# Variance of the channels from diagonals of small TensorE products

**Trace summary.** One profiled execution on the slowest core, in us unless ns is written; L12 is line 12 of the kernel. 1 busy time (PEld: TensorE's weight loads), 2 busy tenths in 40 slices (PEclk: granted clock), 3 DMA queues, 4 the chain that ended last, 5 costly groups with the idle time before them and its releaser, 6 DMA issues.

```text
span 3469.1 us, 230151 instructions
## 1 busy us (share of the span) xinstructions
PE 2899.2 (84%) x98637; PEld 2044.2 (59%) x98637; DVE 2506.5 (72%) x4292; ACT 1131.8 (33%) x2796; POOL 1105.0 (32%) x1460
## 2 busy tenths in 40 slices
PE   6888888888888450665799999999999999999998
PEld 3555555555555450222577777777777777777776
DVE  4777777777777328555577777777777777777777
ACT  1222222222222230000344444444444444444444
POOL 4666666666665105554011111111111111111111
PEclk8999999999999765998799999999999999999999
DMA  7999999999999870997588888888888888888887
GB/s 231 324 327 330 329 324 331 328 322 331 331 329 308 136 101 31 346 355 236 193 300 302 300 302 303 301 301 301 301 301 302 301 301 301 302 300 303 302 300 275
DMA packets 630224, 1001.28 MB, mean 289 GB/s; under 512 B 103712, under 2 KB 464176, under 8 KB 630192
## 3 DMA queue, kind: packets, MB, share of 16 engines
q1 hardware_dynamic: 528816, 912.44, 79.8%
q10 hardware_dynamic: 101376, 88.39, 8.9%
HBM read 639.40 MB, written 361.28 MB: 288 GB/s over the span
## 4 chain that ended last, share of the span: by engine, by line
PE 51%; ACT 14%; issue 13%; ACTq 10%; DMA 7%; DVE 4%; SPq 1%; DVEq 0%; POOL 0%; POOLq 0%
PE bank L598 15%; ACT reg L650 13%; PE bank L589 11%; ACTq L658 6%; PE bank L425 6%; DMA reg<-xh_d 5%; PE bank L436 5%; PE bank L444 4%; PE bank L458 3%; PE bank L569 2%; PE bank L530 1%; PE bank L507 1%; ACT xh L650 1%; DVE reg L870 1%; PE bank L467 1%
## 5 line engine op out<-in xcount | busy, mean ns | idle before, releaser
L650 ACT ACTIVATE reg<-bank 128x512 f32<-128x512 f32 (+2 forms) x1568 | 792.8, 539 | 973.1 <-PE bank L598 945.2
L1063 DVE STREAM_TRANSPOSE reg<-bank 128x256 f32<-128x256 f32 x2048 | 738.8, 418 | 340.0 <-PE bank L615 340.0
L773 POOL TENSOR_TENSOR reg<-reg 128x512 f32<-128x512 f32 x512 | 686.0, 1340 | 431.8 <-PE bank L436 400.7
L1067 DVE SCALAR_TENSOR_TENSOR reg<-reg,m,xht 128x1024 f32<-128x1024 f32 x512 | 657.8, 1285 | 72.1 <-DVE reg L1063 38.2
L598 PE MATMUL bank<-tab,reg 64*128 64x256 f32 x4096 | 695.7, 406 | 0.6 <-DVE reg L1063 0.3
L826 POOL TENSOR_TENSOR reg<-reg,tab 128x64 f32<-128x64 f32 x512 | 165.6, 324 | 1553.3 <-ACT reg L650 827.7
L858 DVE TENSOR_TENSOR reg<-reg 128x512 f32<-128x512 f32 x512 | 529.1, 1034 | 35.4 <-DVE gmask L876 18.9
L615 PE MATMUL bank<-reg 32*32 32x128 f32 x32768 | 548.0, 279 | 1.7 <-DVE reg L1063 1.7
L615 PEld LDWEIGHTS bank<-reg 32*32 32x32 f32 x32768 | 371.9, 103 | 210.3 <-issue 171.7
L589 PE MATMUL bank<-tab,reg 64*128 64x64 f32 x8704 | 444.9, 236 | 45.8 <-ACT reg L650 45.7
L598 PEld LDWEIGHTS bank<-tab,reg 64*128 64x128 f32 x4096 | 460.9, 188 | 28.8 <-issue 1.5
(11 more groups left out here) (126 smaller groups left out, 1759.7 us busy)
## 6 DMA issues: line engine op xcount, KB each, us to landing
reg<-in_x_dram SPq DMA_DIRECT2D x256, 1024.0 KB, 8.4
reg<-in_x_dram SPq DMA_DIRECT2D x512, 512.0 KB, 3.9
out_dram<-reg SPq DMA_DIRECT2D x512, 512.0 KB, 2.9
xh_d<-xh ACTq DMA_DIRECT2D x128, 512.0 KB, 7.1
reg<-xh_d SPq DMA_DIRECT2D x128, 512.0 KB, 5.9
gram_d<-gram ACTq DMA_DIRECT2D x64, 256.0 KB
reg<-gram_d SPq DMA_DIRECT2D x64, 256.0 KB, 4.8
spec_d<-psu ACTq DMA_DIRECT2D x512, 8.5 KB
```

The lines of the kernel that those rows point to most:

```text
L650: copy = lambda o, i, **k: nc.scalar.activation(o, i, ACT.Copy, **k)
L773: nc.gpsimd.tensor_tensor(out=halves[:, q % 2, 1], in0=x_in[:, 2 * q:2 * q + 2, 0], in1=x_in[:, 2 * q:2 * q + 2, 1], op=ALU.subtract).then ...
L1063: ins = v.transpose(o_sb[:, q].rearrange("p n (f w) -> p f n w", f=2)[:, :, :, BL * j:BL * j + BL], bank[4 + j][:, 0:W].rearrange("p (f n ...
L1067: v.scalar_tensor_tensor(out=o_sb[:, q], in0=o_sb[:, q], scalar=m1[:, ds(t * 4 + q, 1)], in1=mwhit[:, :].unsqueeze(1).to_broadcast([P, 4, W]),
```

**Old kernel.**

- median of 3 runs: 3468.51 us (3465.07 to 3469.62)
- profiled execution, its time: 3470.97 us
- its span: 3469.1 us
- granted TensorE clock, mean: 0.955
- TensorE matmul busy: 2899.2 us (84%)
- VectorE busy: 2506.5 us (72%)
- ScalarE busy: 1131.8 us (33%)
- GpSimd busy: 1105.0 us (32%)

**Task.**

```python
def _gn(v, G=32, eps=1e-5):
    B_, C_, H_, W_ = v.shape
    g = v.reshape(B_, G, C_ // G, H_, W_)
    m = jnp.mean(g, axis=(2, 3, 4), keepdims=True)
    s = jnp.var(g, axis=(2, 3, 4), keepdims=True)
    return ((g - m) / jnp.sqrt(s + eps)).reshape(v.shape)
...
x = x + _L0_conv_ref(_gn(x), L0_conv_weight_re, L0_conv_weight_im, L0_conv_bias)
x = x + _L1_conv_ref(_gn(x))
```

**Modification.** VectorE still forms hk C + D in `work`. ScalarE copies C into `c_part`, with column 0 halved. For each of the 34 columns and each half of the 64 pairs, TensorE multiplies a 32-column slice of `work` with the same slice of `c_part` and adds the 32 x 32 product up in PSUM, in four groups of 32 output rows (two by the column's parity, two by the half). VectorE multiplies the sums by a table of diagonals (`strip`) into `tmp`. GpSimd has no part in it any longer.

```diff
+    put("strip", np.concatenate([np.eye(BL)[rows % BL] * (rows // BL % 2 == g)[:, None] for g in range(2)], 1))
...
-        work, _ = cut(reg3, 0, 2, VN, KW)
+        work, a = cut(reg3, 0, 2, VN, KW)
+        c_part, _ = cut(reg3, a, 2, VN, KW)
...
+            with pe.Fori(0, NP // VN // 2) as t:
+                for e in range(2):
+                    pe.wait_ge(*nth("var_base", t * 2 + e + 1))
+                    pe.wait_ge(*nth("var_copied", t * 2 + e + 1))
+                    pe.wait_ge(*nth("var_masked", t * 2 + e - 1))
+                    for y in range(KW):
+                        for g in range(2):
+                            j = 2 * (y % 2) + g
+                            ins = mm(bank[1 + e][BL * j:BL * j + BL, 0:BL], work[:, e, BL * g:BL * g + BL, y],
+                                     c_part[:, e, BL * g:BL * g + BL, y], start=y < 2, stop=y >= KW - 2,
+                                     skip_group_check=True)
+                    ins.then_inc(S["var_sum"], 1)
             pe.wait_ge(*nth("var_ready", 1))
-            mm(bank[1][:, 0:NP], T("ones"), tmp[:, :], **one).then_inc(S["var_mm"], 1)
+            mm(bank[0][:, 0:NP], T("ones"), tmp[:, :], **one).then_inc(S["var_mm"], 1)
...
+            act.wait_ge(*nth("c_final", 1))
+            for i in range(NP // VN):
+                if i >= 2:
+                    act.wait_ge(*nth("var_sum", i - 1))
+                copy(c_part[:, i % 2, :, 1:KW], C[:, VN * i:VN * i + VN, 1:KW])
+                copy(c_part[:, i % 2, :, 0], C[:, VN * i:VN * i + VN, 0], scale=0.5).then_inc(S["var_copied"], 1)
...
-            for i in range(NP // VN):
-                pool.wait_ge(*nth("var_base", i + 1))
-                nc.gpsimd.tensor_tensor(out=work[:, i % 2], in0=work[:, i % 2], in1=C[:, VN * i:VN * i + VN],
-                                        op=ALU.mult).then_inc(S["var_prod"], 1)
...
-            def var_sum(i):
-                dve.wait_ge(*nth("var_prod", i + 1))
-                ch(v.tensor_reduce(out=tmp[:, VN * i:VN * i + VN], in_=work[:, i % 2], axis=AX.X, op=ALU.add))
-                ch(v.scalar_tensor_tensor(out=tmp[:, VN * i:VN * i + VN], in0=work[:, i % 2, :, 0], scalar=-0.5,
-                                          in1=tmp[:, VN * i:VN * i + VN], op0=ALU.mult, op1=ALU.add))
+            dve.sem_inc(S["c_final"], 1)
+            def var_mask(i):
+                dve.wait_ge(*nth("var_sum", i + 1))
+                for g in range(2):
+                    at = VN * i + BL * g
+                    ins = v.tensor_tensor(out=tmp[:, at:at + BL], in0=bank[1 + i % 2][:, 0:BL],
+                                          in1=T("strip")[:, BL * g:BL * g + BL], op=ALU.mult)
+                ins.then_inc(S["var_masked"], 1)
 
             for i in range(NP // VN):
-                s = slice(VN * i, VN * i + VN)
-                ch(v.scalar_tensor_tensor(out=work[:, i % 2], in0=C[:, s], scalar=T("hk"), in1=D[:, s],
-                                          op0=ALU.mult, op1=ALU.add))
-                dve.sem_inc(S["var_base"], 1)
+                v.scalar_tensor_tensor(out=work[:, i % 2], in0=C[:, VN * i:VN * i + VN], scalar=T("hk"),
+                                       in1=D[:, VN * i:VN * i + VN], op0=ALU.mult, op1=ALU.add
+                                       ).then_inc(S["var_base"], 1)
                 if i >= 1:
-                    var_sum(i - 1)
-            var_sum(NP // VN - 1)
+                    var_mask(i - 1)
+            var_mask(NP // VN - 1)
```

More of the change, by code:

```diff
@@ L39 @@
 COLS = dict(hc=KH, wj=2 * KW, hb=H, e0=W, e1=W, rot=P, fold=KW + 1, eye=P, eye32=2 * BL, dc=1, hk=1, hh=1,
-            sgn=1, dcrow=1, pick=PAIRS, ones=P, mean=P)
+            sgn=1, dcrow=1, pick=PAIRS, ones=P, mean=P, strip=2 * BL)
 def columns():
@@ L248, in whiten_kernel @@
             modes_in_in0 modes_in_in1 weights_in0 weights_in1 rows_ready modes_ready weights_ready mode_mm mode_read conv_stored0 conv_stored1 conv_in
-            rot2_mm rot2_act c_ready m1_mm var_base var_prod var_ready var_mm r1_ready
+            rot2_mm rot2_act c_ready c_final m1_mm var_base var_copied var_sum var_masked var_ready var_mm r1_ready
             crs_in00 crs_in01 crs_in10 crs_in11 gram_in0 gram_in1 cr_ready q_half q_mm q_read gram_used
@@ L259, in whiten_kernel @@
                                 x_re_used0=1, x_re_used1=1, x_re_used2=1, x_re_used3=1, xh_mm=2),
-                    scalar=dict(ps_stored=1, xt_mm=5, xh_copied=2, gram_copied=2, rot2_act=4, xt2_copied=2, xh_out0=1,
+                    scalar=dict(ps_stored=1, xt_mm=5, xh_copied=2, gram_copied=2, rot2_act=4,  xt2_copied=2, xh_out0=1,
                                 xh_out1=1, gram_out=1, out_stored0=1, out_stored1=1, out_stored2=1, out_stored3=1),
-                    vector=dict(xt_copied=2, d_copied=1, diag_done=1, rot_read=1, q_read=2, mode_read=2),
+                    vector=dict(var_masked=2, xt_copied=2, d_copied=1, diag_done=1, rot_read=1, q_read=2, mode_read=2),
                     gpsimd=dict(gram_used=2, w_ready=2))
@@ L969, in _ @@
             ch(v.memset(C[:, :, KY], 0.0))
-            def var_sum(i):
-                dve.wait_ge(*nth("var_prod", i + 1))
-                ch(v.tensor_reduce(out=tmp[:, VN * i:VN * i + VN], in_=work[:, i % 2], axis=AX.X, op=ALU.add))
-                ch(v.scalar_tensor_tensor(out=tmp[:, VN * i:VN * i + VN], in0=work[:, i % 2, :, 0], scalar=-0.5,
-                                          in1=tmp[:, VN * i:VN * i + VN], op0=ALU.mult, op1=ALU.add))
+            dve.sem_inc(S["c_final"], 1)
[6 more added lines that the diff above has]
+                ins.then_inc(S["var_masked"], 1)
             for i in range(NP // VN):
-                s = slice(VN * i, VN * i + VN)
-                ch(v.scalar_tensor_tensor(out=work[:, i % 2], in0=C[:, s], scalar=T("hk"), in1=D[:, s],
-                                          op0=ALU.mult, op1=ALU.add))
-                dve.sem_inc(S["var_base"], 1)
+                v.scalar_tensor_tensor(out=work[:, i % 2], in0=C[:, VN * i:VN * i + VN], scalar=T("hk"),
+                                       in1=D[:, VN * i:VN * i + VN], op0=ALU.mult, op1=ALU.add
+                                       ).then_inc(S["var_base"], 1)
                 if i >= 1:
-                    var_sum(i - 1)
-            var_sum(NP // VN - 1)
+                    var_mask(i - 1)
+            var_mask(NP // VN - 1)
+            dve.wait_ge(*nth("var_masked", NP // VN))
             dve.sem_inc(S["var_ready"], 1)
             dve.wait_ge(*nth("var_mm", 1))
-            ch(v.scalar_tensor_tensor(out=r1[:, :], in0=bank[1][:, 0:NP], scalar=4.0 / AREA, in1=ssq[:, :],
+            ch(v.scalar_tensor_tensor(out=r1[:, :], in0=bank[0][:, 0:NP], scalar=4.0 / AREA, in1=ssq[:, :],
                                       op0=ALU.mult, op1=ALU.add))
```

**After the run.** Run time went down by 1.0%.

The changed kernel took 3432.52 us (median of 4 runs, 3427.36 to 3446.08), the kernel before 3468.05 us in the runs beside it (4 runs, 3465.07 to 3469.62). The ratio is 0.9898 with a 95% interval of 0.9879 to 0.9917, that is 29 to 42 us less.

The account below looks back on a forecast made before the run. VectorE's chain was taken to bound the variance stage, the next stage's loads waiting for it. Bases 20, masks 4 and head and tail 3 us make 27 instead of 62.6 us, 35 less: 3434 us, between 3426 and 3447.

Parts of the forecast that it names:

- the stage itself: Variance stage, from first base to the product with ones: 62.6 us before, forecast 27 us, so 35 us go.
- A step had been base plus GpSimd's product: Variance stage before the change: GpSimd's 4.77 us product seems to hold VectorE up; a step costs 7.4 us.
- a 64-element operation of 2.40 us: Sign in the variance chain: the correction has no such work in it; the final one, GpSimd idle, took 0.28 us.
- one base of 7.03 us: Sign in the variance chain: the second base took 7.03 us beside GpSimd's first product.
- Eight bases: Work VectorE keeps in the variance stage: 8 x 2.50 = 20 us.
- head and tail: Variance stage: a first copy, a last round of products and a mask, 3 us together.
- ScalarE's copies: Variance stage: copies of 2,112 and 64 elements, near 2 us a step, running beside the bases.
- TensorE's products: Variance stage: 68 small products a step, 25 to 30 ns each at half the clock, some 2 us, hidden behind the next base.
- The 12 ns that it started from: Line 425's 32,768 sums kept TensorE busy for 390.9 us: 12 ns each, since four column groups overlap.
- the clock that it allowed for: TensorE in the variance stage at half the clock: 25 to 30 ns a small product instead of 12.
- the prediction's three terms: A variance step of the kernel before: base 2.50, reduction 2.43, 64-element correction 2.40 us, given as 7.4 us.
- The prediction's price for products that don't overlap: Variance stage: each product pays 111 + 200 ns, 21 us a step, 169 us in all, about 3578 us; slower: chance 0.02.

**Why the prediction was right.**

The prediction was 3434 us, 35 us less, and the kernel took 3432.5, 35.5 less than before (29 to 42 by its interval). That the two meet within 2 us is partly luck: in the profiles the stage itself gave back 38.0 us, 3 more than forecast, and its start varies by some 10 us between executions.

**The main cause.** The variance is a stage in which nothing else can go on, and VectorE sets its length: 62.6 us in the kernel before, 24.6 us in the changed one. Of each step's work VectorE keeps the base hk C + D (2.48 us) and two small masks (0.28 us together); the product, the sum over columns and the correction of column 0, which cost it about 5 us a step whether it did the product itself or waited for GpSimd, went to TensorE and ScalarE, which had been idle there. The stage behind it starts as soon as it ends, so the time followed: from the stage's end to the end of the kernel it was 2100.1 us before and 2099.8 after.

**A step had been base plus GpSimd's product.** The prediction read this from a 64-element operation of 2.40 us, which took 0.28 us when GpSimd was idle, and from one base of 7.03 us. Runs bear it out from both sides. With the 64-element operation left out, its wait moved into the next base, 4.60 us instead of 2.5, and the time did not change beyond its interval (ratio 0.9992, 0.998 to 1.0004). With half a GpSimd product put beside each step of the changed kernel, the base rose from 2.48 to 4.6 us, the stage from 24.6 to 38.3 us and the time to 3448.7 us. Operations with at most one input in SBUF were not held: the reduction beside a product took 2.42 us, with GpSimd idle 2.42 too, and the masks stayed at 0.28 us a pair.

The timeline of the kernel before, 1306 to 1330 us (start us, us, engine, line, operation; L792 GpSimd's product, L978 the base, L972 the reduction, L973 the 64-element operation), shows it step by step:

```profile
1309.08 4.76 POOL L792 TENSOR_TENSOR reg<-reg 128x2176 f32<-128x2176 f32 x1 [48.43 <-DVEq L980]
1309.10 7.02 DVE L978 SCALAR_TENSOR_TENSOR reg<-reg,tab 128x2176 f32<-128x2176 f32 x1 [0.16 <-DVE reg L978]
1316.26 4.77 POOL L792 TENSOR_TENSOR reg<-reg 128x2176 f32<-128x2176 f32 x1 [2.42 <-DVEq L980]
1316.27 2.42 DVE L972 TENSOR_REDUCE tmp<-reg 128x64 f32<-128x2176 f32 x1
1318.73 2.39 DVE L973 SCALAR_TENSOR_TENSOR tmp<-reg,tmp 128x64 f32<-128x64 f32 x1
1321.15 2.48 DVE L978 SCALAR_TENSOR_TENSOR reg<-reg,tab 128x2176 f32<-128x2176 f32 x1
```

The first product ended at 1313.84, and the base that was issued 0.02 us behind it ended 2.28 us later, nearly its own length. The second product ended at 1321.03, and the 64-element operation right behind it, at 1321.12. That operation reads and writes neither the half of `work` nor the part of C that the product uses then, so it did not wait for the product's data.

The Trainium skill has a rule that fits these waits, in "SBUF — State Buffer", section "SBUF: two separate sides": VectorE and GpSimd share one pair of ports as an exclusive lock, which a VectorE operation with two SBUF inputs or a GpSimd operation that reads SBUF takes for its whole length, first come first served. The trace agrees, with 7.02 us for a base that came second, and 4.64 us for a GpSimd product of 2.47 us that came second.

**What the change did not gain by.** It was not GpSimd's absence as such. With the product moved from GpSimd to VectorE and all else left, the stage was 62.0 us and the time 3469.7 us, the same as before: VectorE does the product in 2.42 us, and a step is then base, product, reduction and correction, 7.6 us of work. The full gain needs both: no GpSimd product beside VectorE, and no product and reduction on it.

**The terms of the sum.** The stage was put at 27 us and took 24.6. Eight bases were put at 20 us and measured 19.7; the masks were put at 4 us and took 2.3, since from the third step to the seventh their products were there before the base ended; head and tail were put at 3 us, and VectorE stood idle for 3.2 us in them, 2.43 of these in the tail. ScalarE's copies, put near 2 us a step, took 2.2 (17.7 us in eight steps; the two records of a step overlap a little). TensorE's products were put at 25 to 30 ns each at half the clock, some 2 us a step, and took 2.5 us, 37 ns each. Two errors lie in that term. The 12 ns that it started from belong to a row of the trace, and a float32 product has two rows in it: 68 products a step are 136 rows (1088 in all for 544 products). And the clock that it allowed for did not matter (below). The two errors went opposite ways, which was luck: 136 rows at 25 to 30 ns would have been 3.4 to 4.1 us a step, longer than VectorE's part, and TensorE would have set the step. As it is, 2.5 us fit into a step of 2.64, narrowly. The step of the kernel before was misread a little too: the prediction's three terms add up to 7.33 us, it wrote 7.4, and the trace has 7.51 from base to base; the forecast did not use this sum, since it started from the 62.6 us of the whole stage.

**The way to the other side.** The prediction's price for products that don't overlap, 21 us a step, did not arise: 1088 rows, of 246 ns each by the trace, kept TensorE busy for only 20.2 us, so some thirteen of them overlap.

**What to carry to other kernels.**

Where VectorE and GpSimd share a stage, look for a tiny VectorE operation with a long duration: it carries a wait that no idle time shows, and removing it moves the wait to the next operation with two SBUF operands. Splitting elementwise work between these two engines can be worth nothing (62.6 us split, 62.0 us on VectorE alone); TensorE and ScalarE worked beside VectorE without lengthening it. Before the cost of small matmuls is taken from another line, count how many rows of the trace one product makes.

**What was not expected of the hardware.**

The rate of the small products did not follow the granted clock. The windows of the changed kernel, for the instructions that touch PSUM (window, length, busy us and instructions of PE, PEld, DVE and ACT, granted clock, DMA share, GB/s):

```profile
1322.40:1324.90 2.50, 2.48 (x141) 2.45 (x144) 0.00 (x0) 0.00 (x0) 0.50 0.02 7
...
1330.80:1333.40 2.60, 2.49 (x136) 2.38 (x136) 0.25 (x2) 0.00 (x0) 1.00 0.00 0
...
1344.10:1346.00 1.90, 1.12 (x2) 0.30 (x2) 0.62 (x3) 0.00 (x0) 1.00 0.03 9
```

At a granted clock of 0.50, the 1.2 GHz level behind 6.2 us in which TensorE had done nothing, 141 rows took 2.48 us; at 1.00, the 2.4 GHz level, 136 took 2.49. So the 18 ns a row are not set by the granted clock. The sums of the first stage (line 425 of the kernel before), of the same shape, take 12 ns a row (390.9 us / 32768); they differ in that one contiguous block is both operands, where the variance reads two tiles with a stride of 34 elements. They also come in shorter runs, 64 rows in about 0.75 us, so the last row's own 200 ns weigh more in their 12 ns; an estimate without that last row is (0.75 - 0.20) us / 63, or 9 ns a row, against (2.49 - 0.25) us / 135, or 17. Whether the stride is the reason wasn't tried.

The work in the stage gave a little back behind it: the product with ones took 1.14 us at a granted clock of 1.00 where it had taken 2.09 us at 0.50, after 62.6 us without TensorE. This 0.95 us is within what the stretch behind the stage varies by.
